# Second stage of a two-layer network: state steps of the first job ahead of the next chunk's late products, last job by halves

**Profile.** The page is one execution under the profiler, slowest core; times in us unless marked ns, Lnnn a source line. Parts: engine busy times, 40 slices in busy tenths (PEclk is TensorE's granted clock), DMA queues, the critical chain, the costliest instruction groups (busy, mean ns, idle before and its releaser), DMA issues.

```text
span 486.6 us, 4142 instructions
## 1 busy us (share of the span) xinstructions
PE 426.3 (88%) x1392; PEld 207.3 (43%) x1392; DVE 328.0 (67%) x663; ACT 189.9 (39%) x307; POOL 20.5 (4%) x35
## 2 busy tenths in 40 slices
PE   4963898799979959999999999999999999999942
PEld 2331565566825435344544444335534333342310
DVE  4999898799646953596988685574636842642543
ACT  1342757533154311445234355252056535325211
POOL 0010211100000000000000000000000000000000
PEclk9996998989999979999999999999999999999977
DMA  6300000120000000000000000000000000000000
GB/s 231 118 1 1 1 0 1 41 100 1 0 2 2 0 0 1 0 1 0 2 0 0 1 5 16 2 0 0 0 1 0 24 0 1 0 0 1 0 22 22
DMA packets 5152, 7.27 MB, mean 15 GB/s; under 512 B 1080, under 2 KB 4236, under 8 KB 4876
## 3 DMA queue, kind: packets, MB, share of 16 engines
q1 hardware_dynamic: 3972, 4.80, 2.9%
q10 hardware_dynamic: 1160, 2.21, 1.2%
HBM read 5.95 MB, written 1.05 MB: 14 GB/s over the span
## 4 chain that ended last, share of the span: by engine, by line
PE 53%; DVE 8%; issue 5%; ACT 4%; POOLq 0%; POOL 0%; DVEq 0%; ACTq 0%
PE ring L1199 19%; PE ring L1178 7%; PE specbank L253 4%; PE ring L1194 4%; PE ring L1180 4%; PE ring L1207 2%; PE timebank L265 2%; PE ring L1220 2%; PE ring L1224 1%; PE ring L1221 1%; PE timebank L274 1%; DVE hm L1385 1%; PE ring L1213 1%; PE ring L1190 1%; PE ring L1215 1%
## 5 line engine op out<-in xcount | busy, mean ns | idle before, releaser
L1199 PE MATMUL ring<-hm,wc 128*128 128x512 f32 x240 | 108.3, 601 | 0.0
L1199 PEld LDWEIGHTS ring<-hm,wc 128*128 128x128 f32 x240 | 44.0, 190 | 63.0 <-issue 55.5
L197 PE MATMUL bankA<-wconv,h2w 128*128 128x256 f32 x128 | 34.0, 412 | 5.1 <-ACT h2w L568 5.1
L1385 DVE SCALAR_TENSOR_TENSOR hm<-xtm,cst,h 128x512 f32<-128x512 bf16 x48 | 33.3, 746 | 7.4 <-ACT h L1300 7.4
L1313 ACT ACTIVATE gts<-ring 128x512 f32<-128x512 f32 x16 | 9.6, 597 | 52.7 <-PE ring L1199 52.7
L1300 ACT ACTIVATE h<-ring,vec 128x512 f32<-128x512 f32 x32 | 21.9, 687 | 18.1 <-PE ring L1180 15.7
L197 PEld LDWEIGHTS bankA<-wconv,h2w 128*128 128x128 f32 x128 | 24.7, 203 | 9.5 <-ACT h2w L568 5.8
L1458 DVE SCALAR_TENSOR_TENSOR f2e<-hl,f2e 128x512 f32<-128x512 f32 x8 | 5.5, 691 | 32.9 <-ACT hl L1341 32.9
L1194 PE MATMUL ring<-hm,wc 64*128 64x512 f32 x80 | 22.6, 641 | 0.3 <-DVE hm L1385 0.3
L265 PE MATMUL timebank<-cst,abc 128*128 128x256 f32 x96 | 22.6, 394 | 0.0
L1213 PE MATMUL ring<-xn,wc 128*128 128x512 f32 x16 | 10.8, 762 | 12.8 <-DVE xn L1453 12.6
(11 more groups left out here) (256 smaller groups left out, 754.9 us busy)
## 6 DMA issues: line engine op xcount, KB each, us to landing
wc<-in_w_c SPq DMA_DIRECT2D x1, 1664.0 KB, 7.0
cst<-in_const ACTq DMA_DIRECT2D x1, 1096.0 KB
out<-xall SPq DMA_DIRECT2D x8, 128.0 KB, 1.9
wc<-in_x_feat SPq DMA_DIRECT2D x1, 768.0 KB, 12.1
bconv<-in_bcast SPq DMA_DIRECT2D x1, 512.0 KB, 6.6
wc<-in_k_time ACTq DMA_DIRECT2D x1, 512.0 KB
wc<-in_x_feat ACTq DMA_DIRECT2D x1, 256.0 KB, 3.6
wa<-in_w_a SPq DMA_DIRECT2D x1, 256.0 KB, 3.5
```

The costliest lines, as they stand in the source:

```text
L197: pe.matmul(at, h2w[:, n, h * P + tap:h * P + tap + P], wconv[:, tap, :], start=(tap == 0), stop=False)
L1199: ins = pe.matmul(dst[:, :], wc[:, at:at + P], hm[:, seat(j, made + g - 1), :], start=False, stop=(g == PAIRS - 1))
L1385: dve.scalar_tensor_tensor(hm[:, seat(j, k), :], picked, cst[:, C_EG + g:C_EG + g + 1], h[:, g, :], ALU.is_equal, ALU.mult).then_inc(S["hm ...
```

**Starting point.**

| | before |
|---|---|
| time, median of 3 runs (lowest to highest) | 487.36 us (486.51 to 487.36) |
| profiled execution: its own time / its span | 488.38 / 486.6 us |
| mean granted TensorE clock | 0.962 |
| TensorE products busy | 426.3 us (88%) |
| VectorE busy | 328.0 us (67%) |
| ScalarE busy | 189.9 us (39%) |
| chain that ended last, by engine | PE 53%, DVE 8%, issue 5%, ACT 4% |

**Computes.**

```python
x = layernorm(x + recurrence(x)); x = layernorm(x + fp8_product(x))
x = layernorm(x + convolution_block(x))      # irfft(rfft(x) * rfft(k)), gates, W_out
x = layernorm(x + experts(x))

def experts(x):                               # D = 128, 8 experts of 64 hidden, top 2
    probs = softmax(gelu(x @ w_r1 + b_r1) @ w_r2 + b_r2); top_p, top_i = top_k(probs, 2)
    v, integrated = 0, x
    for _ in range(2):
        ctx = concat([integrated, v])
        for each of the shared and the two chosen experts:
            alpha, beta, gate = split(gelu(ctx @ w1 + b1) @ w2 + b2)
            v_s = sigmoid(alpha) * v - softplus(beta) * (integrated - mu)
            x_s = integrated + 0.1 * sigmoid(gate) * v_s
        x_next, v_next = weighted sums of x_s, v_s
        halt = sigmoid(gelu(x_next @ w_h1 + b_h1) @ w_h2 + b_h2)
        refined = gelu(x_next @ w_f1 + b_f1) @ w_f2 + b_f2
        integrated = integrated + halt * refined * integration_weight
        v = v_next
    return integrated
```

**Change tried.** In job 0 VectorE runs only the part of the chunk's frequency products that the running inverse transform needs (`products_now`), then the state steps, then the late part. TensorE gives the last hidden product of job 1 after the transpose of chunk 1, `turn_back(1)` ahead of `route_hidden(2)`, and waits for the cast of the identity only at its first use. In job 7 the alpha steps go slot by slot (1, 2, 0), the gate products, the state steps, the tail, refine, the transposes and the normalisation go by halves of 256 tokens (`half` 0 and 1, one of each batch row), and the normalisation of job 6 moves in between them. The halves of the last transposes go to the two banks of the frequency products. ScalarE's functions and `post_gate`, `post_last` and `tail` take the same slice `at` as `pair` does.

```diff
@@ -971,8 +971,9 @@
                 project_out(1)
                 tail(0, "halt")
                 forward(2, 0)
-                hiddens(1)
+                hiddens(1, 0, HU - 1)
                 turn(1)
+                hidden(1, HU - 1)
                 route_hidden(1)
                 beta(1)
                 logits(1)
@@ -993,8 +994,8 @@
                 tail(1, "halt")
                 forward(3, 0)
                 turn(2)
+                turn_back(1)
                 route_hidden(2)
-                turn_back(1)
                 hiddens(3)
                 logits(2)
                 pair(2, GATE)
@@ -1039,9 +1040,16 @@
                 whole_tail(6)
                 alpha(7)
                 turn_back(6)
-                pair(7, GATE)
-                whole_tail(7)
-                turn_back(7)
+                pair(7, GATE, 0)
+                pair(7, GATE, 1)
+                for b in range(BATCH):
+                    for what in ("f1a", "f1b", "h1"):
+                        tail(7, what, b)
+                for b in range(BATCH):
+                    for what in ("f2", "halt"):
+                        tail(7, what, b)
+                for b in range(BATCH):
+                    turn_back(7, b)
...
@@ -1097,8 +1109,8 @@
                 for j, (c, rnd) in enumerate(JOBS):
                     if rnd == 0:
                         continue
-                    sp.wait_ge(S["out_ready"], rounds_done(j) + 1)
                     for b in range(BATCH):
+                        sp.wait_ge(S["out_ready"], rounds_done(j) + 1 + (b if j == NJ - 1 else 0))
                         sp.dma_start(out[b, c * WIN:(c + 1) * WIN, :].rearrange("(h p) d -> p h d", p=P),
                                      xall[:, c * TILES + b * HALVES:c * TILES + (b + 1) * HALVES, :]).then_inc(S["out_sent"], 16)
                 sp.wait_ge(S["out_sent"], CHUNKS * BATCH * 16)
@@ -1110,14 +1122,16 @@
                     pool.tensor_tensor(normB[3][:, :], normB[2][:, :], neghalf[:, :], ALU.pow).then_inc(b_rstd, 1)
 
                 def pow_last(k):
+                    half = k - (CHUNKS - 1)
+                    at = slice(0, TILES) if half < 0 else slice(half * HALVES, (half + 1) * HALVES)
                     pool.wait_ge(S["c_var"], k + 1)
-                    pool.tensor_tensor(normC[3][:, :], normC[2][:, :], neghalf[:, :], ALU.pow).then_inc(S["c_rstd"], 1)
+                    pool.tensor_tensor(normC[3][:, at], normC[2][:, at], neghalf[:, at], ALU.pow).then_inc(S["c_rstd"], 1)
 
                 pow_long(1)
                 pow_long(2)
                 pow_last(0)
                 pow_long(3)
-                for k in range(1, CHUNKS):
+                for k in range(1, CHUNKS + 1):
                     pow_last(k)
 
             @block.tensor
@@ -1151,6 +1165,8 @@
                     ins.then_inc(S["full"], 1)
 
                 def spread(c):
+                    if c == 0:
+                        pe.wait_ge(S["ident_cast"], 1)
                     pe.wait_ge(S["picked"], c + 1)
                     for k in range(3):
                         dst = bank(N["spread", c, k])
...
-                def pair(j, part):
+                def pair(j, part, half=None):
                     c, rnd = JOBS[j]
-                    first, second = bank(N["ctl", j, 1, part]), bank(N["ctl", j, 2, part])
+                    at = part_of(half)
+                    first, second = bank(N["ctl", j, 1, part, half]), bank(N["ctl", j, 2, part, half])
...
                     pe.wait_ge(S["oh_ready"], c + 1)
-                    pe.matmul(first[:, :], be2split[0:3 * EXPERTS, cols], ohT[0:3 * EXPERTS, c % 2, :], start=True, stop=False)
-                    pe.matmul(second[:, :], be2split[HID:HID + 3 * EXPERTS, cols], ohT[HID:HID + 3 * EXPERTS, c % 2, :], start=True, stop=False)
+                    pe.matmul(first[:, at], be2split[0:3 * EXPERTS, cols], ohT[0:3 * EXPERTS, c % 2, at], start=True, stop=False)
+                    pe.matmul(second[:, at], be2split[HID:HID + 3 * EXPERTS, cols], ohT[HID:HID + 3 * EXPERTS, c % 2, at], start=True, stop=False)
...
                     for dst, made in ((first, 0), (second, PAIRS)):
                         for g in range(1, PAIRS):
                             pe.wait_ge(S["hm_ready"], TILES_HM * j + g + (1 if made == 0 else PAIRS))
-                            at = W_E2 + g * CTRL + part * P
-                            ins = pe.matmul(dst[:, :], wc[:, at:at + P], hm[:, seat(j, made + g - 1), :], start=False, stop=(g == PAIRS - 1))
+                            w = W_E2 + g * CTRL + part * P
+                            ins = pe.matmul(dst[:, at], wc[:, w:w + P], hm[:, seat(j, made + g - 1), at], start=False, stop=(g == PAIRS - 1))
...
-                def turn_back(j):
-                    pe.wait_ge(S["refined"], j + 1)
-                    pe.wait_ge(gate_done, CC * inverses[0])
-                    after(pe, S["out_ready"], turned_back[0])
-                    turned_back[0] += 1
-                    for q in range(TILES):
-                        ins = pe.transpose(Yb[1][:, q * P:(q + 1) * P], base[:, q * P:(q + 1) * P], ident)
+                def turn_back(j, half=None):
+                    pe.wait_ge(S["refined"], j + 1 + (half or 0))
+                    if half is None:
+                        dst, tiles = Yb[1], range(TILES)
+                        pe.wait_ge(gate_done, CC * inverses[0])
+                        after(pe, S["out_ready"], turned_back[0])
+                        turned_back[0] += 1
+                    else:
+                        dst, tiles = Xb[half], range(half * HALVES, (half + 1) * HALVES)
+                        pe.wait_ge(prod_done, 2 * CHUNKS)
+                    for q in tiles:
+                        ins = pe.transpose(dst[:, q * P:(q + 1) * P], base[:, q * P:(q + 1) * P], ident)
                     ins.then_inc(S["y_turned"], 1)
...
+                def post_alpha_slots(j):
+
                     sp, gp = sps[j % 2], gts[j % 2]
+                    for slot in (1, 2, 0):
+                        dve.wait_ge(S["kept"], N["ctl", j, slot, ALPHA, None])
+                        s.link(dve.scalar_tensor_tensor(al[:, slot, :], al[:, slot, :], 1.0, vs(JOBS[j][0]), ALU.add, ALU.mult))
+                        s.link(dve.scalar_tensor_tensor(sp[:, slot, :], al[:, slot, :], 0.5, sp[:, slot, :], ALU.mult, ALU.add))
+                        if slot:
+                            s.go(dve.tensor_tensor(sp[:, slot, :], sp[:, slot, :], weights(j)[:, slot - 1, :], ALU.mult))
+                    s.link(dve.scalar_tensor_tensor(gp[:, 0, :], gp[:, 0, :], 1.0, sp[:, 0, :], ALU.add, ALU.mult))
+                    s.go(dve.scalar_tensor_tensor(gp[:, 0, :], gp[:, 0, :], scal[:, SWDT:SWDT + 1], state(j), ALU.mult, ALU.add))
+
+                def post_gate(j, half=None):
+                    sp, gp = sps[j % 2], gts[j % 2]
+                    at = part_of(half)
                     s.wait()
-                    dve.wait_ge(S["kept"], N["ctl", j, 1, GATE])
-                    s.link(dve.scalar_tensor_tensor(gp[:, 1, :], gp[:, 1, :], 1.0, sp[:, 1, :], ALU.add, ALU.mult))
-                    s.go(dve.scalar_tensor_tensor(gp[:, 1, :], gp[:, 1, :], 0.5 * DT, gp[:, 0, :], ALU.mult, ALU.add))
-
-                def post_last(j):
+                    dve.wait_ge(S["kept"], N["ctl", j, 1, GATE, half])
+                    s.link(dve.scalar_tensor_tensor(gp[:, 1, at], gp[:, 1, at], 1.0, sp[:, 1, at], ALU.add, ALU.mult))
...
+                def refine(j, half=None):
                     c, rnd = JOBS[j]
-                    dve.wait_ge(S["kept"], N["tail", j, "halt"])
-                    s.link(dve.scalar_tensor_tensor(f2e[:, :], hl[:, :], 1.0, f2e[:, :], ALU.add, ALU.mult))
+                    at = part_of(half)
+                    dve.wait_ge(S["kept"], N["tail", j, "halt", half])
+                    s.link(dve.scalar_tensor_tensor(f2e[:, at], hl[:, at], 1.0, f2e[:, at], ALU.add, ALU.mult))
                     if rnd == 0:
                         dve.tensor_tensor(xs(c), f2e[:, :], x3T(c), ALU.add).then_inc(S["refined"], 1)
                     else:
-                        dve.tensor_tensor(base[:, :], f2e[:, :], base[:, :], ALU.add).then_inc(S["refined"], 1)
+                        dve.tensor_tensor(base[:, at], f2e[:, at], base[:, at], ALU.add).then_inc(S["refined"], 1)
+
+                def turned(j, half):
+
+                    src = Yb[1] if half is None else Xb[half]
+                    some = slice(0, TILES) if half is None else slice(half * HALVES, (half + 1) * HALVES)
+                    stats, mv, ve, rstd = normC
+                    scratch = stats[:, some, :], mv[:, some, :], ve[:, some], rstd[:, some]
+                    c, k = JOBS[j][0], rounds_done(j) + (half or 0)
+                    y = src[:, :].rearrange("p (q d) -> p q d", q=TILES)[:, some, :]
+                    return k, y, xall[:, c * TILES:(c + 1) * TILES, :][:, some, :], scratch
+
```

(86 more changed lines are left out.)

47 lines of the change are left out of this document (22 added, 25 removed).

**Predicted.** Where the change acts first, TensorE was taken to wait for VectorE. Gains of 3.7 + 2.4 + 1.4 + 7.8 = 15.3 us, less 0.8 for VectorE's queue, gave 472.9 us, range 469.5 to 477.5.

**After the run.** Run time went down by 3.4%.

| | before | after |
|---|---|---|
| time, median of 4 executions (lowest to highest) | 487.36 us (486.51 to 490.86) | 470.67 us (469.94 to 471.45) |
| ratio of the times, 95% interval | | 0.9661 (0.9643 to 0.9679) |
| span of the profiled execution | 486.6 us | 469.6 us |
| mean granted TensorE clock | 0.962 | 0.974 |

The change makes the kernel 16.7 us faster. Views of the trace after the change answer to the rows shown of before.

The account below looks back on a forecast made before the run.

Parts of the forecast that it names:

- The late products out of the way: In job 0, moving the next chunk's late spectral products behind xn brings xn 3.7 us forward.
- The clock: Between 164 and 190 us, granted clock 0.87 loses 3.4 us, mostly behind TensorE's gap; 2.4 us counted back.
- Pass-through: From 190 to 455 us TensorE is busy nearly throughout, so early gains pass through; 0.8 us deducted for VectorE's queue.
- The small moves: Reordered transpose, route and turn_back fill gaps of 0.9 and 0.7 us, moved identity-cast wait gives 0.3; 1.4 us in all.
- The end: In job 7, first tail product 7.1 us earlier, then about 14.1 us to the last normalisation instead of 14.8; 7.8 us gained.
- The way in which it could have ended slower: Early gain swallowed from 190 to 450 us, some 20 extra 0.7 us last-tail steps outweigh 11 us: 489 us; slower 0.015.

**Why the prediction came true, and where it was too small.**

The change was forecast to take the kernel from 487.4 to 472.9 us, in two places: an early one, where a job's state steps go ahead of the next chunk's late products, and the end, where the last job is cut up. It measured 470.67 us, 16.7 us less instead of 14.5. Read from the trace, the stretches that the change touches gave 16.5 us. The surplus of 2.0 us over the forecast is 0.7 us that was not lost on the way, 0.6 us at the last stores, 0.5 us of clock and 0.3 us at the end, less 0.1 us of small differences.

**Main cause.** In both places VectorE did work that nobody waited for yet ahead of the steps that TensorE waited for (and at the end began the alpha steps only when all three slots were there), and TensorE paid twice, in idle time and then in clock. The early order alone, put into the old kernel, brought 6.5 us in the trace (its median was 481.6 us instead of 486.9, 5.3 us less with an interval of 3.0 to 6.7). At the end, 8.1 us were gained up to the last normalisation. With the alpha steps slot by slot and the normalisation moved back, but no halves, it was 6.8 us (29.22 to 22.42 from the transpose of the job before); the halves brought the other 1.3 us. Of the time at the end 1.9 us was clock: with TensorE's gap ahead of the last tail filled by idle products in the old kernel, the tail took 12.85 us instead of 14.77.

**The late products out of the way: right.** 3.7 us were forecast, and the first tail product came 3.65 us earlier. The late products were still done in time for their own readers: TensorE was busy in all of the 11.07 us from that product to the next forward transform.

**The clock: right in kind, too small in size.** 2.4 us were forecast from a mean granted clock of 0.87 over 26 us; it was 2.86 us. In the old kernel the 45 TensorE instructions behind the gap ran 13.93 us at a mean granted clock of 0.79; now they run 11.07 us at 1.00. That the idle time is the cause, and not the order on VectorE, was shown without any change of that order, by keeping TensorE busy in both gaps of the old kernel with products that nothing reads: xn came as late as before, the clock stayed at 1.00, the same 45 instructions took 11.10 us, and the kernel took 483.1 us instead of 486.9. The Trainium skill, "TensorE: Matmul & The Clock Gate", Part 1, says that the hardware gates the engine's clock by how busy it has been, and that "the default state is throttled, and activity releases the throttle"; the filled gaps agree with it, at 1.00 against 0.79.

**Pass-through: the step that failed.** The forecast took off 0.8 us for what VectorE's queue would swallow between 190 and 455 us. Next to nothing was swallowed: the lead was 8.18 us at 197 us and 8.31 us at 446 us, 0.26 us of it gained on the way by a small move and 0.13 us lost. TensorE set the pace there: it is busy for 69.0 of 69 us from 183 to 252 us, VectorE for 55.5 us. The old trace has the same picture (191 to 260 us: 68.1 and 54.7 us), and no row stood behind the deduction.

**The small moves: right in sum, for partly wrong sizes.** 1.4 us were counted and 1.42 measured. The last hidden product of job 1, moved behind the transpose of chunk 1, filled its gap wholly (0.98 us). `turn_back` ahead of the route product was counted with a gap of 0.7 us and brought 0.26: its input, the refined state, was not there yet. One line of the timeline of the changed kernel shows it:

```profile
257.48 0.66 PE L1271 MATMUL timebank<-cst,base 128*128 128x128 f32 x4 [0.40 <-DVE base L1501]
```

TensorE still idles 0.40 us ahead of that transpose, because it waits for VectorE's base, finished behind the normalisation of chunk 2. The move of the wait on the identity cast gave 0.18 us, not 0.3.

**The end: 7.8 us forecast, 8.1 measured, with two terms off in opposite ways.** The first tail product was to come 7.1 us earlier and came 6.7 us earlier. The lateness is a wait that the forecast had not counted: the first half's xn was ready at 453.27 us, but TensorE was still on the second half's gate products and took it at 454.05. The tail was to take 14.1 us and took 13.3. No run separates what made it shorter than forecast, and the 14.1 us had no sum behind them. The trace shows two things that go that way: the clock was 1.00 while TensorE worked on the tail's products (454.05 to 461.09 us), and GpSimd's power on two columns took 0.69 us instead of 1.01 on four, so VectorE idled 0.81 us for it where 1.12 was assumed, twice. The steps of 256 tokens took 0.42 us where 0.45 was assumed. The Trainium skill, "VectorE: DVE Perf Modes", section "The TRN2 errata", gives (N + 151) cycles at 0.96 GHz for a float32 tensor_tensor of N elements. By that formula an estimate is 0.42 us for 256 and 0.69 us for 512, and the trace agrees with 0.42 and 0.69 us: half the tokens cost 61% of the whole. A whole tail took 12.80 us with the same clock, so the halves lengthen the tail and win by starting it 1.86 us earlier.

**What was not in the sum.** The two last stores used to leave together after the last normalisation; now only the second half's does. From the last normalisation to the end of the span it takes 2.22 us instead of 2.78, which is 0.56 us. It is there in every run that kept the halves (2.2 to 2.3 us) and in none without (2.76 to 2.8). With the 1.3 us up to the last normalisation it makes the 1.9 us that the whole kernel lost when only the halves were taken back (472.59 against 470.67 us).

**The parts of the end depend on each other.** Putting only the normalisation of the job before back into its old place cost 4.4 us at the last normalisation and 4.7 us in time: 3.26 us of start and 1.14 us of tail, at a granted clock of 0.57 for 4 us of it. Alpha steps in one piece cost 1.7 us in the trace (2.4 us in time). Both put back, with the halves alone left, the end was 29.05 us after the transpose, within 0.2 us of the old kernel's 29.22: TensorE idled 5.47 us, and the six short first products ran at the low clock. So, up to the last normalisation, the halves are worth 1.3 us when the other two hold the clock up, and nearly nothing without them.

The way in which it could have ended slower, short steps that cost as much as whole ones and an early gain that is swallowed, did not come about: a short step cost 0.42 us against 0.69, and the early gain was all there. Its price was loosely added up too: 20 steps of 0.7 us are 14 us, 3 us more than the 11 us taken out, which gives about 490 us and not 489.

**What stays open.** 0.5 us of the 17.0 us between the two spans were already there at the start of the second stage, which the change does not touch. The starts of that stage lay between 136.9 and 139.0 us in the traces, so this is a spread of the executions. The medians differ by 16.7 us.

**What to carry to other kernels.**

Look in the timeline for work on the feeding engine that stands between the input and the product that the bottleneck waits for, and that nobody needs yet; put it behind. Count such a gap with the slower clock behind it: here taking 3.65 us out of an idle time of 5.52 us gave another 2.86 us. Where the trace shows the bottleneck busy nearly throughout, expect a lead to be kept, as it was here over 250 us, and cut the last job into halves only once the gap ahead of its tail is small.

**What the runs showed of the hardware.**

The granted clock did not fall after every gap. TensorE idled 1.86 us (early gap, new order), 1.57 us (alpha whole) and 2.23 us (job 7 whole) ahead of a tail, and the products behind ran at full speed. After 3.10 us the first two products (two instructions each) ran at full speed and the fourth at half (1.22 us for a form that takes 0.67 at full clock), and after 5.47, 5.52 and 7.07 us they ran at half from the first on. The fall can thus come in the middle of the work behind a gap, which had not been expected.

Nor is the length of the gap all. The two lines below are the last transposes of the changed kernel and of the one with the alpha steps in one piece. The gap ahead of them is 1.50 us in both; in the changed kernel the granted clock is 0.50 (462.5 to 463.3 us) and they take 0.69 us, in the other it is 1.00 and they take 0.44.

```profile
462.59 0.69 PE L1271 MATMUL specbank<-cst,base 128*128 128x128 f32 x2 [1.50 <-DVE base L1501]
```

```profile
464.33 0.44 PE L1271 MATMUL specbank<-cst,base 128*128 128x128 f32 x2 [1.50 <-DVE base L1501]
```

At the start of the second stage TensorE idles about 2.6 us in the traces with the moved wait. In the run with the alpha steps in one piece the granted clock from 137 to 145 us was 0.79, and the 1.6 us by which that execution had started the stage earlier were gone at the forward transform at 146.64 us; in the changed kernel the stretch from 138.6 to 146.6 us had 1.00, and the transform began at 146.61. This costs some 1.6 us in one execution and not in another of nearly the same program, so a forecast can't count on either.

Work that nothing reads can pay: 13 products of 128 x 512 float32 in two gaps made the old kernel 3.8 us faster, because TensorE then kept its full clock behind the gaps (1.00 instead of 0.79 and 0.74).
